# Two token blocks take turns on the projection weights, and the output weight is loaded in four pieces

## The edit

The list of groups is now written out. The first 48 groups go: queries of block 0, queries of block 1, keys of block 0, values of block 0, keys of block 1, values of block 1; from block 2 on the order is as before. Block 1 is centred and its statistics are taken ahead of group 0 (its tokens lie in seven buffers where the value weight comes later), its scaling stands in groups 0 to 5. The steps of the key and value weights are spread over groups 8 to 21. Each later block's four statistics tiles are three groups apart, not in pairs, with one token buffer in place of two. The slots of the feed-forward side work begin 5 to 6 groups later and lie 15 groups apart per eight rows, not 16. The output weight's four loads are issued at groups 82, 86, 90 and 94, not all at 82.

```diff
@@ -34,34 +34,33 @@
 SQK, SV = 96, 64
 
 
-def g0(b):
-    return 24 * b if b < 4 else 96 + 16 * (b - 4)
+
+GROUPS = [(b, kind, j) for kind, b in (("q", 0), ("q", 1), ("k", 0), ("v", 0), ("k", 1), ("v", 1))
+          for j in range(8)]
+GROUPS += [(b, kind, j) for b in range(2, 8) for kind in ("qkv" if b < 4 else "kv") for j in range(8)]
+VCOUNT = [sum(kind == "v" for b, kind, j in GROUPS[:g]) for g in range(NG + 1)]
+FIRST_OF = [[g for g in range(NG) if GROUPS[g][0] == b][0] for b in range(8)]
+END_OF = [[g for g in range(NG) if GROUPS[g][0] == b][-1] + 1 for b in range(8)]
 
 
 def group(g):
-    if g < 96:
-        b, r = g // 24, g % 24
-        return (b, "q", r) if r < 8 else (b, "k", r - 8) if r < 16 else (b, "v", r - 16)
-    b, r = 4 + (g - 96) // 16, (g - 96) % 16
-    return (b, "k", r) if r < 8 else (b, "v", r - 8)
+    return GROUPS[g]
 
 
 def qk_before(g):
-    if g < 96:
-        return 16 * (g // 24) + min(g % 24, 16)
-    return 64 + 8 * ((g - 96) // 16) + min((g - 96) % 16, 8)
+    return g - VCOUNT[g]
 
 
 def v_before(g):
-    return g - qk_before(g)
+    return VCOUNT[g]
 
 
 def ln_slot(b):
-    return 9 if b == 1 else g0(b - 1) - 3
+    return 29 if b == 2 else FIRST_OF[b - 1] - 3
 
 
 def nat_slot(n):
-    return 11 + 4 * n
+    return 17 + 15 * n // 4
 
 
 def sc_slot(k):
@@ -69,11 +68,11 @@
 
 
 def rb_slot(k):
-    return 28 + 16 * k
+    return 33 + 15 * k
 
 
 def task_slot(j):
-    return 29 + 16 * (j // 9) + 16 * (j % 9) // 9
+    return 34 + 15 * (j // 9) + 15 * (j % 9) // 9
 
 
 
@@ -94,12 +93,17 @@
     return 20 + 44 * f // 32
 
 
-CONV = {0: (8, 12), 1: (12, 16), 5: (16, 20), 6: (20, 24)}
-CONV.update({7 + q: (24 + 3 * q, 27 + 3 * q) for q in range(8)})
-CONV.update({100 + 3 * q: (48 + q, 49 + q) for q in range(16)})
-WABS = {1: (1, 0), 2: (1, 1), 4: (2, 0), 5: (2, 1)}
-WSC = {4: 1, 7: 2, 97: 3}
-MAXROWS = {5: 1, 8: 2, 101: 3}
+CONV = {0: [8, 9, 10, 11], 1: [12, 13, 14, 15]}
+for q in range(32):
+    CONV.setdefault(8 + 3 * q // 7, []).append(16 + q)
+for q in range(16):
+    CONV[105 + 3 * q] = [48 + q]
+
+
+WABS = {1: (1, 0), 2: (1, 2), 3: (1, 4), 4: (1, 6), 6: (2, 0), 7: (2, 2), 8: (2, 4), 9: (2, 6)}
+WALL = {5: 1, 10: 2, 100: 3}
+MAXROWS = {10: 1, 15: 2, 107: 3}
+WSC = {7: 1, 13: 2, 104: 3}
 ORDER = (2, 3, 0, 1)
 
 
...
@@ -428,26 +431,33 @@
                 load_xtok(0, t)
             load_xT(0, 0)
             load_xT(0, 1)
-            load_w(0)
+            for p in range(4):
+                load_w(0, p)
+            for t in range(4):
+                load_xtok(1, t)
+            load_xT(1, 0)
             sp.dma_start(out=BV, in_=bv_h).then_inc(s_bv, 16)
             sp.dma_start(out=NAT[0:16, :], in_=v_h).then_inc(s_v, 16)
-            load_w(1)
-            load_w(2)
+            load_xT(1, 1)
+            for p in range(4):
+                load_w(1, p)
+            sp.wait_ge(s_xtfree, 8)
+            for p in range(4):
+                load_w(2, p)
             for i in range(NG + 4):
-                for b in range(1, 8):
+                for b in range(2, 8):
                     s0 = ln_slot(b)
-                    if i == max(s0 - 12, 0):
-                        load_xtok(b, 0)
-                        load_xtok(b, 1)
+                    for t in range(4):
+                        if i == s0 - 16 + 3 * t:
+                            load_xtok(b, t)
                     if i == s0 - 6:
-                        load_xtok(b, 2)
-                        load_xtok(b, 3)
                         load_xT(b, 0)
                     if i == s0 - 5:
                         load_xT(b, 1)
-                if i == 82:
-                    sp.wait_ge(s_mm, 80)
-                    load_w(3)
+                for p in range(4):
+                    if i == 82 + 4 * p:
+                        sp.wait_ge(s_mm, 80)
+                        load_w(3, p)
                 for j in range(NT):
                     if i == task_slot(j) - 2:
                         load_task(j)
...
@@ -646,17 +658,18 @@
             pe.wait_ge(s_idn, 1)
             stats_rows(0)
             max_rows(0)
+            stats_rows(1)
             for g in range(NG):
                 b, kind, j = group(g)
-                if g == 10:
+                if g == 3:
                     pe.wait_ge(s_v, 16)
-                    pe.wait_ge(s_wsc, 3)
+                    pe.wait_ge(s_wsc, 1)
                     for dc in range(8):
                         last = pe.matmul(PS[5][:, dc * 16:(dc + 1) * 16],
                                          lhsT=NAT[0:16, dc * 128:(dc + 1) * 128],
                                          rhs=fbT[0:16, :], start=True, stop=True)
                     last.then_inc(s_fvp, 1)
-                for c in range(1, 8):
+                for c in range(2, 8):
                     if g == ln_slot(c) + 3:
                         stats_rows(c)
                 for k in range(8):
@@ -670,7 +683,7 @@
                     else:
                         pe.wait_ge(s_vt, v_before(g - 5) + 1)
                 for dc in range(8):
-                    if g == g0(b):
+                    if g == FIRST_OF[b]:
                         pe.wait_ge(s_x2, 8 * b + dc + 1)
                     if b == 0 and kind != "v" and j % 4 == 0:
                         pe.wait_ge(s_wc, (0 if kind == "q" else 16) + 2 * j + dc + 1)
...
@@ -1054,9 +1067,12 @@
                 ln_mul(0, dc)
                 if dc > 0:
                     ln_x2(0, dc - 1)
+            ln_x2(0, 7)
+            for t in range(4):
+                bn_tile(1, t)
             w_max_all(0)
-            ln_x2(0, 7)
             w_scales(0)
+            ln_rows(1)
             for c in range(8):
                 conv(c)
             for i in range(NG):
@@ -1067,21 +1083,26 @@
                     evict_v(i)
                 if i > 0 and group(i - 1)[1] != "v":
                     qk_low(i - 1)
-                for c in range(*CONV.get(i, (0, 0))):
+                for c in CONV.get(i, ()):
                     conv(c)
                 if i in WSC:
                     w_scales(WSC[i])
-                if 86 <= i < 90:
-                    w_max3(i - 86)
-                if i in (2, 5, 90):
-                    w_max_all({2: 1, 5: 2, 90: 3}[i])
-                if i == 12:
+                if i == 3:
                     fv_task()
-                for c in range(1, 8):
+                if i % 4 == 3 and 87 <= i < 103:
+                    w_max3((i - 87) // 4)
+                if i in WALL:
+                    w_max_all(WALL[i])
+                if i < 4:
+                    ln_mul(1, 2 * i)
+                    ln_mul(1, 2 * i + 1)
+                if 2 <= i < 6:
+                    ln_x2(1, 2 * i - 4)
+                    ln_x2(1, 2 * i - 3)
+                for c in range(2, 8):
                     r = i - ln_slot(c)
-                    if r in (-8, -5):
-                        bn_tile(c, 2 * (r + 8) // 3)
-                        bn_tile(c, 2 * (r + 8) // 3 + 1)
+                    if r in (-14, -11, -8, -5):
+                        bn_tile(c, (r + 14) // 3)
                     if r == -3:
                         ln_rows(c)
                     if 6 <= r <= 13:
@@ -1216,7 +1237,7 @@
             def ln_h(b, dc):
                 ac.wait_ge(s_xn, 8 * b + dc + 1)
                 if dc == 0 and b >= 2:
-                    ac.wait_ge(s_mm, g0(b - 1))
+                    ac.wait_ge(s_mm, END_OF[b - 2])
                 ac.activation(out=xp_h(b, dc), in_=xt(b, dc), func=AF.Identity,
                               scale=1.0).then_inc(s_xh, 1)
 
@@ -1295,7 +1316,11 @@
                     w_abs(0, dc - 3)
             for p in range(5, 8):
                 w_abs(0, p)
-            for c in range(8):
+            ln_sqrt(1)
+            for c in range(4):
+                conv(c)
+            bc_rows(1)
+            for c in range(4, 8):
                 conv(c)
             for i in range(NG):
                 b, kind, j = group(i)
@@ -1303,12 +1328,15 @@
                     evict_qk(i)
                 if i > 0 and group(i - 1)[1] == "v":
                     v_high(v_before(i - 1))
-                for p in range(8):
-                    if i in WABS and p // 4 == WABS[i][1]:
-                        w_abs(WABS[i][0], p)
-                for c in range(*CONV.get(i, (0, 0))):
+                if i in WABS:
+                    w_abs(WABS[i][0], WABS[i][1])
+                    w_abs(WABS[i][0], WABS[i][1] + 1)
+                if 1 <= i < 5:
+                    ln_h(1, 2 * i - 2)
+                    ln_h(1, 2 * i - 1)
+                for c in CONV.get(i, ()):
                     conv(c)
-                for c in range(1, 8):
+                for c in range(2, 8):
                     r = i - ln_slot(c)
                     if r == -4:
                         ln_sqrt(c)
@@ -1416,9 +1444,11 @@
                 gp.wait_ge(s_xT[q % 3], 16 * (q // 3 + 1))
```

(43 more changed lines are left out.)

## The program it belongs to

```python
# x: (4, 4096, 1024) f32; 16 heads of 64
h = layernorm(x)
Q, K, V = (heads(h @ W.T + b) for W, b in ((Wq, bq), (Wk, bk), (Wv, bv)))
attn = sin(30.0 * (Q @ K.T / 8))
x = x + (merge(attn @ V) @ Wo.T + bo)
h = layernorm(x)
f = bitlinear(h, w_fc) + gate * (h @ v.T @ fast_b.T @ u.T)   # ternary weights
x = x + bitlinear(relu(f) ** 2, w_proj)
```

## Baseline

| | |
|---|---|
| time, median of 3 runs | 2963.61 us (2957.4 to 3036.68) |
| the profiled execution: its own time | 2937.62 us |
| span of its slowest core | 2936.1 us (all cores: 2921.3 to 2936.1) |
| mean granted TensorE clock, die 0 / die 1 | 0.975 / 0.981 |
| TensorE busy in the span | 2669.9 us (91%) |
| VectorE busy | 2034.2 us (69%) |
| ScalarE busy | 1652.5 us (56%) |
| DMA, mean over the span | 101 GB/s |

### Its profile

The page is one execution under the profiler, slowest core; times in us unless marked ns, Lnnn a source line. Parts: engine busy times, 40 slices in busy tenths (PEclk is TensorE's granted clock), DMA queues, the critical chain, the costliest instruction groups (busy, mean ns, idle before and its releaser), DMA issues.

```text
span 2936.1 us, 45971 instructions; the slowest of 8 cores (2921.3 to 2936.1 us)
## 1 busy us (share of the span) xinstructions
PE 2669.9 (91%) x16032; PEld 1290.3 (44%) x16032; DVE 2034.2 (69%) x1915; ACT 1652.5 (56%) x2000; POOL 159.0 (5%) x94
## 2 busy tenths in 40 slices
PE   3799999898888888888888888899999999999999
PEld 1344444343444444444444444444444444444444
DVE  5775768785999999999999999897812311311321
ACT  4643444444999999999999999543301300310310
POOL 0110111110000000000000000251000000000000
PEclk8778999999999999999999999999999999999999
DMA  7346777657231313120202010355511211211200
GB/s 255 112 149 204 224 223 215 209 177 204 60 94 37 94 37 94 37 80 9 66 8 69 9 37 26 126 189 180 166 65 58 72 72 44 72 72 44 72 29 29
DMA packets 185742, 295.11 MB, mean 101 GB/s; under 512 B 14240, under 2 KB 121760, under 8 KB 184880
## 3 DMA queue, kind: packets, MB, share of 16 engines
q1 hardware_dynamic: 185520, 292.16, 32.1%
HBM read 219.75 MB, written 72.36 MB: 99 GB/s over the span
## 4 chain that ended last, share of the span: by engine, by line
PE 46%; DVE 23%; issue 15%; ACT 7%; DMA 5%; DVEq 4%; SPq 1%; ACTq 0%; POOL 0%; POOLq 0%
DVE LO L1113 17%; PE psa L848 15%; PE psa L820 6%; PE psa L821 6%; ACT SIN L1342 5%; PE psa L689 4%; PE psa L691 4%; PE psa L682 2%; PE psa L684 2%; PE psa L713 2%; DMA TC<-wfcT 1%; DMA PW<-wprojT 1%; PE psa L723 1%; DVEq L959 1%; DVE TPJb L1020 1%
## 5 line engine op out<-in xcount | busy, mean ns | idle before, releaser
L1113 DVE SCALAR_TENSOR_TENSOR LO<-SIN 128x3072 f16<-128x3072 bf16 x342 | 1119.8, 3342 | 11.1 <-ACT SIN L1342 11.1
L1342 ACT ACTIVATE SIN<-psa,wk 128x1024 f32<-128x1024 f32 x1024 | 1050.2, 1137 | 27.3 <-PE psa L713 12.2
L713 PE MATMUL psa<-QS,KS 128*64 128x512 f16 x4096 | 554.3, 382 | 80.4 <-ACT SIN L1342 70.7
L848 PE MATMUL psa<-TPJb,R 128*128 128x512 bf16 x1920 | 419.8, 379 | 0.0
L713 PEld LDWEIGHTS psa<-QS,KS 128*64 128x64 f16 x4096 | 258.0, 109 | 312.0 <-issue 211.5
L820 PE MATMUL psa<-X2T,TFC 128*128 128x512 bf16 x1024 | 388.0, 379 | 0.4 <-DMA TFC<-tfc_d 0.4
L821 PE MATMUL psa<-X2T,TFC 128*128 128x512 bf16 x1024 | 387.9, 379 | 0.0
L723 PE MATMUL psa<-LO,VS 128*64 128x512 f16 x2048 | 286.4, 381 | 91.5 <-DVE LO L1113 90.8
L689 PE MATMUL psa<-XP,W 128*128 128x512 f16 x768 | 307.8, 401 | 15.2 <-DVE W L960 8.8
L691 PE MATMUL psa<-XP,W 128*128 128x512 f16 x768 | 307.4, 400 | 0.0
L723 PE MATMUL psa<-SIN,VS 128*64 128x512 bf16 x2048 | 299.8, 390 | 0.0
(11 more groups left out here) (128 smaller groups left out, 2332.9 us busy)
## 6 DMA issues: line engine op xcount, KB each, us to landing
TFC<-tfc_d SPq DMA_DIRECT2D x32, 1024.0 KB, 5.3
NAT<-wfc SPq DMA_DIRECT2D x32, 512.0 KB, 5.8
k_d<-HL SPq DMA_DIRECT2D x64, 256.0 KB, 4.0
v_d<-VHL SPq DMA_DIRECT2D x32, 512.0 KB, 5.2
TC<-wfcT SPq DMA_DIRECT2D x64, 256.0 KB, 4.1
KS<-k_d SPq DMA_DIRECT2D x64, 256.0 KB, 4.4
VS<-v_d SPq DMA_DIRECT2D x32, 512.0 KB, 6.0
NATP<-wproj SPq DMA_DIRECT2D x32, 512.0 KB, 5.2
```

What stands on the lines that cost most here:

```text
L713: last = pe.matmul(PS[2 * (s % 3) + hh][half * 64:(half + 1) * 64, :], lhsT=k_st(pc, kt, hh, half), rhs=QS[u % 2][:, hh * 512:(hh + 1) * 512],
L848: last = pe.matmul(PS[3 + n % 3], lhsT=r2(hl, f)[:, tt * 128:(tt + 1) * 128], rhs=TPJ[f][:, eh * 512:(eh + 1) * 512], start=(k == 0 and hl ...
L1113: ve.scalar_tensor_tensor(LO[g % 2][:, 0:n], sin_hi(g, 0, n), -CAV, SIN[g % 3][:, 0:n], ALU.mult, ALU.add).then_inc(s_lo, 1)
L1342: ac.activation(out=SIN[s // 3 % 3][:, (s % 3) * 1024:(s % 3 + 1) * 1024], in_=PSA[:, (s % 3) * 1024:(s % 3 + 1) * 1024], func=AF.Sin, sca ...
```

## Forecast, written ahead of the run

TensorE should bound the projection stage, but in the opening it waits for weights from ScalarE and VectorE. Terms -15 - 8 + 5 + 3 - 5 = -20 us gave 2944 us, range 2918 to 2968.

## On the chip

Run time went down by 0.66%.

| | before | after |
|---|---|---|
| time, median of 6 runs | 3000.14 us (2954.51 to 3195.53) | 2941.32 us (2936.47 to 3154.57) |
| ratio after / before | | 0.9934, 95% interval 0.9908 to 0.9959 |
| profiled execution: its own time / its span | 2937.62 / 2936.1 us | 2936.56 / 2935.0 us |
| start of attention, mean of 8 cores | 711.5 us | 706.8 us |
| TensorE idle, 45 to 695 us, mean of 8 cores | 38.3 us | 12.8 us |

The last two rows are sums over stretches of 5 us, and attention starts with its first matmul. The change makes the kernel faster by 0.66%, about 20 us. The two profiled executions show only 1 us, though: the one of before took 17 us less than the fastest of its timed runs.

A forecast was written before the change was run, and what follows sets the result against it.

The forecast's parts named there:

- all later stretches at their old length: After the changed projection stage: all later stages keep their length, so no term in the sum.
- Waits in the opening: Projection opening: two thirds of TensorE's 22.6 us of waits for scaled and converted weights come back, 15 us.
- 40 groups of cover: Block 0 and 1 taking turns: the same weight conversions have 40 groups of cover, where block 0 alone gave 24.
- First group 5 us later: Start of projections: block 1's normalization moves ahead of the first group, which comes about 5 us later.
- Clock in the opening: Projection opening: the granted clock of 0.72 to 0.76 rises with fuller work, counted as 8 us gained.
- Block 1's queries 3 us later: Groups 1 to 9: ScalarE's copies, weight maxima and evictions together delay the start of block 1's queries, 3 us more.
- Output weight spread: Late projections: spreading the output weight's load takes back only 5 us of idle time, which mostly has other causes.
- The other side: Groups 1 to 14: ScalarE and VectorE fall behind, stalls merely move, denser tasks add some: about 2980 us.

## Looking back

### Why the sum came out, and which steps of the prediction failed

The forecast was 20 us less (2944 us, 0.9934 of the 2963.61 us known then); the measured ratio is 0.9934 and the time 2941.32 us. Its sum was -15 (waits for converted weights in the opening) - 8 (clock there) + 5 (later first group) + 3 (block 1's queries wait) - 5 (output weight spread) = -20, with all later stretches at their old length.

**The step that failed outright is that last one: what TensorE's granted clock does after the opening was put at nothing.** In the two profiled executions, busy time x (1 - clock) from 160 to 695 us rose from 20.3 to 53.5 us (means of the cores), and attention started only 4.7 us earlier, at 706.8 us. Where the clock stayed near 1.00 the change brought far more: attention began at 676.0 us, not 696.9, with all weights zero in both kernels, and on six cores of another execution of the changed kernel at 669.8 us (694.0 in the old order with the spread load, at the same clock), while two cores of that execution, with a clock of 0.81 for some 155 us, began at 702.5 and 708.0. This term is larger than any of the sum and varies by execution and by pair of cores. Whether the change itself makes it likelier stays open. The time of the chip is that of its slowest core, so it decides how much of the gain is seen.

The other terms:

- **Waits in the opening, forecast -15 us: right in kind, too small, and the main cause of the outcome.** From the first group's eviction to 160 us TensorE was idle for 21.2 us before and 0.0 after; at a clock of 1.00, all weights zero in both, for 27.2 and 3.0 us. With everything of the change but the spread load TensorE was idle for 13 to 16 us by core between 45 and 160 us, the later first group included, and with the spread load alone in the old order for 29 to 34; core 0 had done 99 more matmuls by 160 us. So nearly all of this idle time came back, not two thirds. (The forecast's "40 groups of cover" is a slip: the list of groups puts the last group of block 0 at 31, which makes 32.)
- **First group 5 us later: mis-sized, 10.7 us.** Its first matmul is 3.9 us later (means), but its eviction starts at 66.5 us, not 55.8. The eight subtractions of block 1 were left out, being GpSimd's. They take 11.89 us over the last four conversions of the first group, and VectorE's two passes take 1.59 and 1.49 us there instead of 0.69 and 0.42. With the subtractions cut to 8 columns that was gone, the eviction came 7.5 us earlier, and the kernel took 2916.0 us beside 2926 to 2928 for the changed one. That the sum came out is in part luck: this error and the one above, 6 us each, cancel.
- **Clock in the opening, -8 us: about right.** Busy time x (1 - clock) between 45 and 160 us fell from 18.5 to 11.9 us, and from 10.4 to 4.7 with zero weights (means of the cores).
- **Block 1's queries 3 us later: wrong, at most 2.2 us.** Between 80 and 120 us, where group 8 falls, TensorE has no idle time in the changed kernel's first profile and 0.5 to 2.2 us by core in the one at a clock of 1.00, where the old order has 8 to 14: ScalarE's copies of block 1 are through in time.
- **Output weight spread, -5 us: about right as idle time, not to be seen in the time alone.** Spread alone, in the old order, it takes TensorE's idle time between 400 us and the last matmul of the projections from 14.6 to 9.1 us, but the wait at the end of the stage grows from 11.0 to 14.9 us, attention starts 2.9 us earlier and the kernel takes 1.0002 of its time (0.9973 to 1.0032). In the new order, with the burst put back, the six cores near a clock of 1.00 are idle for 20.9 us from 160 us to the last matmul, with the spread load for 10.7. The 18.60 us wait for a task's load is gone from the chain; others end last in its place (a task's store, 11.95 us). That the idle time after 400 us nearly vanishes in the changed kernel's first profile (0 to 3 us) is the clock's doing: at 0.90 a group takes so long that side work keeps up. With the clock at 1.00 it is 5.7 to 16.0 us there.

The other side was argued from stalls that merely move and from denser tasks. The stalls didn't move: at a clock of 1.00, all weights zero, the idle time from 160 us to the last matmul is 15.3 us in the old order and 14.6 in the new. Within it 3 us are new, between 160 and 280 us; no run tells whether the denser slots bring them. The lead is kept to the end of the stage. Between 45 and 600 us, core 0 of the old order (weights zero) did 2359 matmuls and that of the changed kernel, run again with its own weights, 2502: a lead of 143, 9 groups, 31 us at 0.215 us each. TensorE's last matmul of the projections ends at 657 us, not 688, and attention starts 27.6 us earlier. First the changed kernel's first matmul of attention, then the old order's, with TensorE's idle time before it:

```profile
672.46 2.77 PE L726 MATMUL psa<-QS,KS 128*64 128x512 f16 x12 [15.05 <-DVE TV L1049]
```
```profile
700.04 2.77 PE L713 MATMUL psa<-QS,KS 128*64 128x512 f16 x12 [11.94 <-DVE TV L1036]
```

The wait itself, 7 to 17 us in every profile, is in both kernels, and the queue shows why. The changed kernel first (start, time over which the x issues stood, all on SyncE's queue), then the last stores of the old order:

```profile
650.18 3.05 SPq L417 DMA_DIRECT2D KS<-k_d  x2
653.27 0.65 SPq L423 DMA_DIRECT2D VS<-v_d  x1
653.96 2.15 SPq L417 DMA_DIRECT2D KS<-k_d  x2
656.21 17.73 SPq L397 DMA_DIRECT2D v_d<-VHL  x4
```
```profile
689.74 11.79 SPq L394 DMA_DIRECT2D v_d<-VHL  x3
```

The last four stores of values stand behind attention's first loads, the evictions wait for the stores' buffers (ScalarE 22.50 us in the changed kernel, 19.87 in the old order), and attention waits for the evictions. This is read from the traces; no run took the loads out of the way.

### What to carry to other kernels

Where a matmul stage starves on weights that are being prepared, feeding each weight to two blocks pays by the idle time of that opening, here nearly all of it, and by the clock that the fuller engine is granted there. Price the side work that moves forward by what it does to the engine beside it, not by its own length. A burst of loads can be spread and give its idle time back, and the time still not show it, when the wait at the end of the stage grows by most of it: follow a gain to the start of the next stage. And look at the granted clock of every core and stretch before believing a difference of one per cent between two profiles.

### What the runs showed of the hardware

- **A granted clock of 0.81 under full load, that comes and goes.** TensorE was full, and the granted clock fell from 1.00 (the level of 2.4 GHz) to 0.81 for 100 to 155 us or by turns of 5 to 40 us. It hits cores in pairs: in the changed kernel's first profile the clocks of cores 0 and 1, 2 and 3, 4 and 5, 6 and 7 agree within 0.02 in 96 or more of the 98 stretches of 5 us from 160 to 650 us, those of cores 0 and 2 in 63. And it needn't hit the whole die. Cores 5 and 6 of one die, the changed kernel run again:

```profile
180.00:330.00 150.00, 150.00 (x597) 66.25 (x596) 93.83 (x164) 62.79 (x101) 22.36 (x16) 0.81 0.69 192
```
```profile
180.00:330.00 150.00, 150.00 (x724) 71.79 (x722) 110.86 (x194) 68.86 (x113) 24.18 (x16) 1.00 0.80 229
```

In three profiled executions (zero weights twice, the spread load alone) no long stretch at 0.81 is seen, with all eight cores as busy. The Trainium skill's page "TensorE: Matmul & The Clock Gate", section "Seeing it yourself", tells of a peak-current limit at 13/16 of the clock that follows the operands' data and takes a whole die for as long as the load lasts. The level agrees (0.81); that it holds a whole die and stays with the load does not agree with these traces. That data matters isn't settled by them.

- **GpSimd holds VectorE up.** While eight f32 subtractions ran on GpSimd (11.89 us, 1.49 each), VectorE's 128x512 passes went at one per 1.5 us, `tensor_scalar` passes of 0.42 us and two-input passes of 0.69 us alike; with the subtractions cut to 8 columns they took 0.42 and 0.69 again. GpSimd lost nothing that shows: its eight took 11.88 us in the kernel before too. The Trainium skill's page "SBUF — State Buffer", section "Who interferes with whom", has them share one pair of ports, held by one instruction at a time; the trace agrees, and the equal pace of unlike passes is how it looks.
